# Weighing the attention values: one head over the whole array, or four heads in 32 columns each

### Which function is being tuned?

```python
k = x @ Wk                                   # x: 8 x 512 x 128, k and v: 8 x 512 x 16
v = x @ Wv
q = jnp.einsum('btc,qcd->bqtd', x, Wq)       # 8 heads
wei = jnp.einsum('bqtd,bsd->bqts', q, k) * c ** (-0.5)
wei = jnp.where(causal, wei, -jnp.inf)
wei = jax.nn.softmax(wei, axis=-1)
out = jnp.einsum('bqts,bsd->btqd', wei, v).reshape(b, t, -1)
return out @ Wp + bp
```

### What was edited?

`va` becomes 32 columns wide (16 values, 16 ones) and is the same for all heads. A head's product goes to 32 partitions of `p_o`, and four heads are multiplied in turn, block by block, once all four are cut. `ex` has a place for each of the 8 heads, where two took turns. ScalarE copies the whole bank once to `pob`, and SyncE sorts it with 8 transfers of 16 partitions into `ob` and `ob_den`. The places of the weighing, of `sums`, `invert`, `normalise`, `split_out` and `output` in the order of their engines move. The pieces not shown are the sizes of `ex` and `pob`, the declaration of the semaphores, the single copy in `values` where there were eight, and `cut_future`, now in two calls of two blocks each.

```diff
-            va = sb("va", [P, 2, NQ, J, P])
+            va = sb("va", [P, 2, J, 2 * DH])
...
-                pool.memset(va[:], 0.0).then_inc(s_pm, 1)
-                pool.wait_ge(s_pm, 4)
-
-                for hd in range(NQ):
-                    one = (64 if hd < 4 else 0) + DH * (hd % 4)
-                    pool.memset(va[:, :, hd, :, one:one + DH], 1.0)
+                pool.memset(va[:, :, :, DH:2 * DH], 1.0)
...
+                    with sp.Fori(0, N) as n:
+                        for half in range(2):
+                            sp.wait_ge(s_po, 2 * n + half + 2)
+                            for j in range(HALF):
+                                row = DH * (HALF * half + j)
+                                sp.dma_start(ob[row:row + DH, :],
+                                             pob[32 * j:32 * j + DH, half, :]).then_inc(s_cp[half], 16)
+                                sp.dma_start(ob_den[row:row + DH, :],
+                                             pob[32 * j + DH:32 * j + 2 * DH, half, :]).then_inc(s_cp[half], 16)
...
-                    def weigh(n, par, hd):
-
-                        pe.wait_ge(s_cut, n * NQ + hd + 1)
-                        if hd % HALF == 0:
-                            pe.wait_ge(s_po, 2 * n + hd // HALF + 1)
+                    def weigh(n, par, half):
+
+                        pe.wait_ge(s_cut, n * NQ + HALF * (half + 1))
+                        pe.wait_ge(s_po, 2 * n + half + 1)
                         for b in range(J):
-                            last = nc.tensor.matmul(p_o[:, b * P:T], va[:, par, hd, b, :],
-                                                    ex[:, hd % 2, COL[b]:COL[b] + WID[b]],
-                                                    start=(hd % HALF == 0 and b == 0),
-                                                    stop=(hd % HALF == HALF - 1 and b == J - 1))
+                            for j in range(HALF):
+                                last = nc.tensor.matmul(p_o[32 * j:32 * j + 32, b * P:T], va[:, par, b, :],
+                                                        ex[:, HALF * half + j, COL[b]:COL[b] + WID[b]],
+                                                        start=b == 0, stop=b == J - 1)
                         last.then_inc(s_pv, 1)
...
-                            if hd > 0:
-                                weigh(n, par, hd - 1)
-                            elif before:
-                                weigh(n - 1, 1 - par, NQ - 1)
+                            if hd == HALF:
+                                weigh(n, par, 0)
+                            if hd == 0 and before:
+                                weigh(n - 1, 1 - par, 1)
...
-                            if hd == 5 and before:
+                            if hd == 6 and before:
                                 output(n, n - 1, "o")
...
-                        nc.scalar.activation(ob[num, :], p_o[num, :], ACT.Copy)
-                        nc.scalar.activation(ob_den[num, :], p_o[den, :], ACT.Copy).then_inc(s_po, 1)
+                        nc.scalar.activation(pob[:, half, :], p_o[:], ACT.Copy).then_inc(s_po, 1)
...
-                            if hd == HALF:
+                            if hd == HALF + 1:
                                 sums(n, 0)
...
-                        dve.wait_ge(s_po, 2 * n + 3)
+                        dve.wait_ge(s_cp[0], 2 * HALF * 16 * (n + 1))
+                        dve.wait_ge(s_cp[1], 2 * HALF * 16 * (n + 1))
...
                         stack(n, f, fp, "q1")
                         maxima(f, 0)
-                        if before:
-                            invert(n - 1, 1)
                         stack(n, f, fp, "q2")
                         maxima(f, 1)
                         if before:
-                            normalise(n - 1)
+                            invert(n - 1, 0)
                         maxima(f, 2)
                         stack(n, f, fp, "q3")
+                        if before:
+                            invert(n - 1, 1)
                         maxima(f, 3)
                         if before:
+                            normalise(n - 1)
+                        maxima(f, 4)
+                        if before:
                             split_out(n - 1)
```

More of the change, by code:

```diff
@@ L1211, in two_block_kernel @@
             mT = sb("mT", [P, 2, T], F32R)
-            ex = sb("ex", [P, 2, 3 * T])
+            ex = sb("ex", [P, NQ, 1280])
+            pob = sb("pob", [P, 2, T])
             ob = sb("ob", [P, T])
@@ L1262, in two_block_kernel @@
             s_po = sem("t_sums_copied")
+            s_cp = [sem("t_sums_sorted_0"), sem("t_sums_sorted_1")]
             s_rd = sem("t_reciprocal")
@@ L1274, in cut_future @@
                         pool.sem_inc(s_go, 1)
-                        first = ex[:, hd % 2, :].rearrange("p (b t) -> p b t", b=3)[:, :, 0:P]
+                        first = ex[:, hd, 0:2 * T].rearrange("p (b t) -> p b t", b=2)[:, :, 0:P]
                         pool.affine_select(out=first, in_=first, compare_op=ALU.is_ge, fill=0.0, base=0,
-                                           pattern=[[0, 3], [1, P]], channel_multiplier=-1)
-                        other = ex[:, hd % 2, COL[3]:COL[3] + P]
+                                           pattern=[[0, 2], [1, P]], channel_multiplier=-1)
+                        other = ex[:, hd, 2 * T - P:2 * T + P].rearrange("p (b t) -> p b t", b=2)
                         pool.affine_select(out=other, in_=other, compare_op=ALU.is_ge, fill=0.0, base=0,
-                                           pattern=[[1, P]], channel_multiplier=-1).then_inc(s_cut, 1)
+                                           pattern=[[0, 2], [1, P]], channel_multiplier=-1).then_inc(s_cut, 1)
                     with pool.Fori(0, N) as n:
@@ L1284, in _ @@
                             cut_future(n, hd)
+                @block.sync
+                def _(sp):
+                    with sp.Fori(0, N) as n:
[7 more added lines that the diff above has]
+                                             pob[32 * j + DH:32 * j + 2 * DH, half, :]).then_inc(s_cp[half], 16)
                 @block.tensor
@@ L1420, in _ @@
                     turn(N - 1, 1, front=False)
-                    weigh(N - 1, 1, NQ - 1)
+                    weigh(N - 1, 1, 1)
                     output(N - 1, N - 1, "last")
@@ L1442, in exp @@
                         act.wait_ge(s_ss, n * NQ + hd + 1)
-                        act.wait_ge(s_pv, n * NQ + hd + 1)
-                        nc.scalar.activation(ex[:, hd % 2, 0:1280], p_st[:, 0:1280], ACT.Exp, scale=SCALE).then_inc(s_ex, 1)
+                        act.wait_ge(s_pv, 2 * n + hd // HALF + 1)
+                        nc.scalar.activation(ex[:, hd, :], p_st[:, 0:1280], ACT.Exp, scale=SCALE).then_inc(s_ex, 1)
                     def sums(n, half):
-                        num = slice(64 * half, 64 * half + 64)
-                        den = slice(64 - 64 * half, 128 - 64 * half)
-                        act.wait_ge(s_pv, n * NQ + HALF * (half + 1) + 2)
+                        act.wait_ge(s_pv, 2 * n + half + 3)
                         act.wait_ge(s_at, n + 1)
-                        nc.scalar.activation(ob[num, :], p_o[num, :], ACT.Copy)
-                        nc.scalar.activation(ob_den[num, :], p_o[den, :], ACT.Copy).then_inc(s_po, 1)
+                        nc.scalar.activation(pob[:, half, :], p_o[:], ACT.Copy).then_inc(s_po, 1)
                     def store(n, m, what):
@@ L1464, in turn @@
                                 high(n, "k")
+                            if front and hd <= 3:
+                                high(n, f"q{hd}")
                             if hd == 0 and before:
                                 sums(n - 1, 1)
-                            if front and hd <= 3:
-                                high(n, f"q{hd}")
                             if front and hd == 4:
                                 copy(n, "v", vT[:])
-                            if hd == HALF:
+                            if hd == HALF + 1:
                                 sums(n, 0)
-                            if hd == 5 and before:
+                            if hd == 6 and before:
                                 store(n, n - 1, "o")
@@ L1515, in values @@
                         dve.wait_ge(s_pa, use(n, "vt") + 1)
[L1516 to L1520, removed]
+                        nc.vector.tensor_copy(va[:, fp, :, 0:DH],
+                                              p_a[:].rearrange("p (j c) -> p j c", j=J)[:, :, 0:DH]).then_inc(s_pad, 1)
                     def maxima(f, hd, p_s=p_s):
@@ L1564, in turn @@
                         stack(n, f, fp, "q0")
-                        if before:
-                            invert(n - 1, 0)
                         stack(n, f, fp, "q1")
                         maxima(f, 0)
-                        if before:
-                            invert(n - 1, 1)
                         stack(n, f, fp, "q2")
@@ L1573, in turn @@
```

(9 more changed lines are left out.)

### What did one profiled run look like?

One profiled execution on the slowest core, in us unless ns is written; L12 is line 12 of the kernel. 1 busy time (PEld: TensorE's weight loads), 2 busy tenths in 40 slices (PEclk: granted clock), 3 DMA queues, 4 the chain that ended last, 5 costly groups with the idle time before them and its releaser, 6 DMA issues. The chain is left out here.

```text
span 1337.7 us, 17180 instructions
## 1 busy us (share of the span) xinstructions
PE 1158.8 (87%) x5107; PEld 873.1 (65%) x5107; DVE 1007.9 (75%) x1655; ACT 734.9 (55%) x976; POOL 338.9 (25%) x365
## 2 busy tenths in 40 slices
PE   3378836999999999965799999999987799999998
PEld 2145425888888888843466666666656688888886
DVE  7579956899899989987556556655662489999997
ACT  2369966887887888842133343343342455555553
POOL 2000003555555555532011111111121111111110
PEclk9679967999999999976599999999997899999999
DMA  3010010000000000000000000000004000000000
GB/s 81 5 60 0 0 46 18 0 1 0 0 0 0 0 0 0 0 6 1 0 1 1 1 1 0 0 0 0 0 1 117 1 0 9 8 8 8 8 8 16
DMA packets 26903, 13.56 MB, mean 10 GB/s; under 512 B 8696, under 2 KB 25840, under 8 KB 26864
## 3 DMA queue, kind: packets, MB, share of 16 engines
q1 hardware_dynamic: 26864, 13.08, 3.5%
HBM read 10.98 MB, written 2.10 MB: 10 GB/s over the span
## 5 line engine op out<-in xcount | busy, mean ns | idle before, releaser
L995 POOL PARTITION_BROADCAST e_gb<-e_rows x192 | 260.6, 1359 | 557.4 <-DVE e_hg L920 214.4
L916 DVE TENSOR_TENSOR hg<-hg,e_gb 128x1024 f32<-128x1024 f32 x128 | 170.9, 1336 | 40.1 <-ACT hg L873 24.6
L873 ACT ACTIVATE hg<-e_p_up,b1T 128x512 f32<-128x512 f32 x256 | 162.5, 687 | 69.6 <-PE e_p_up L73 67.7
L934 DVE TENSOR_TENSOR e_g_lo<-hg,e_g_hi 128x1024 fp32r<-128x1024 f32 x128 | 156.1, 1220 | 4.3 <-ACT e_g_hi L883 2.5
L1364 PE MATMUL p_o<-ex,va 128*128 128x512 f32 (+3 forms) x512 | 152.0, 440 | 1.6 <-ACT ob_den L1453 1.5
L873 ACT ACTIVATE e_hg<-e_p_up,bT 128x512 f32<-128x512 f32 x128 | 81.2, 686 | 125.1 <-PE e_p_up L73 113.1
L1444 ACT ACTIVATE ex<-p_st 128x1280 f32<-128x1280 f32 x64 | 79.3, 1238 | 120.4 <-PE p_st L1354 119.7
L883 ACT ACTIVATE e_g_hi<-hg 128x1024 fp32r<-128x1024 f32 x128 | 135.7, 1060 | 3.9 <-DVE hg L916 3.9
L1525 DVE TENSOR_REDUCE mxs<-p_s 128x1 f32<-128x128 f32 x240 | 101.0, 484 | 46.4 <-PE p_s L1319 46.3
L1364 PEld LDWEIGHTS p_o<-ex,va 128*128 128x128 f32 x512 | 94.3, 192 | 55.2 <-issue 33.7
L1276 POOL TENSOR_SCALAR_AFFINE_SELECT ex<-ex 128x384 f32<-128x384 f32 x64 | 34.2, 535 | 336.0 <-ACT ex L1444 336.0
(11 more groups left out here) (333 smaller groups left out, 2469.5 us busy)
## 6 DMA issues: line engine op xcount, KB each, us to landing
xres<-in_L_attn_x_dram SPq DMA_DIRECT2D x8, 256.0 KB, 5.0
hg<-in_L_ffn_w_dram SPq DMA_DIRECT2D x1, 2048.0 KB, 8.4
w_raw<-in_L_ffn_w_dram SPq DMA_DIRECT2D x4, 512.0 KB, 6.0
out_dram<-xres SPq DMA_DIRECT2D x8, 256.0 KB, 2.3
wr<-in_L_ffn_W_dram SPq DMA_DIRECT2D x1, 1024.0 KB, 5.5
az<-in_L_ffn_A_dram SPq DMA_DIRECT2D x12, 32.0 KB, 3.6
wg_raw<-in_L_attn_W_g_dram SPq DMA_DIRECT2D x1, 288.0 KB, 3.4
br<-in_L_ffn_B_dram SPq DMA_DIRECT2D x2, 128.0 KB, 5.8
```

The costliest lines, as they stand in the source:

```text
L873: last = nc.scalar.activation(h[:, e % 2, c, :], p_up[:, e % B, c, :], act_fn, bias=bias_up[:, e, c:c + 1])
L916: nc.vector.tensor_tensor(g[:, e % 2, :, :], h[:, e % 2, :, :], gb[:, e % 2, :].unsqueeze(1).broadcast_to([P, 2, T]), ALU.mult).then_inc(s ...
L934: nc.vector.tensor_tensor(g_lo[:, e % BUFS, :, :], g[:, e % 2, :, :], raw(g_hi[:, e % BUFS, :, :]), ALU.subtract).then_inc(s_lo, 1)
L995: pool.partition_broadcast(gb[:, e % 2, :], rows_in[row:row + 1, (e // ROWS) % 2, :], channels=P).then_inc(s_gb, 1)
```

### How long did it take before?

| | us |
|---|---|
| median of 3 runs | 1333.46 (1332.51 to 1334.73) |
| profiled execution, span | 1337.7 |
| TensorE busy in matmuls | 1158.8 (87%) |
| VectorE busy | 1007.9 (75%) |
| ScalarE busy | 734.9 (55%) |
| GpSimd busy | 338.9 (25%) |
| first and last start of a weighing matmul | 670.3, 998.5 |

### What was predicted before the run?

The prediction took TensorE as the attention loop's limit, with a second chain close behind. From 1333.5 us it took 31 us for seven sequences and 5 for the last, added 3 for transfers: 1300 us, within 1275 to 1332.

### What happened to the run time?

New time over old: 0.9921, so faster.

The kernel after takes 1323.66 us (median of 4 runs, 1321.34 to 1326.92), the kernel before 1333.57 us in the same comparison (4 runs, 1332.51 to 1334.73). The ratio is 0.9921, with a 95% interval of 0.9900 to 0.9942: about 10 us faster, where 33 us were forecast.

What follows compares the result with a forecast made beforehand.

Steps and rivals of the forecast that it cites:

- That weighing would cost TensorE less: Attention loop: four heads on different array columns overlap by a factor of two, gaining about 9 us of TensorE per sequence.
- That not all of it would count, because scores and maxima alternate: Attention loop: eight heads at 3.1 us need 25 us, so the period becomes about 39 us, 4.5 us less.
- an estimate of 10 us around them: Each sequence, before the first score and after the last maximum: 10 us of copies, projections and placing.
- two hold-ups by weighing: Score and maxima chain: weighing four heads at a stretch holds it up twice per sequence, by about 2 us each.
- The forecast's way to the other side: Weighing: 32-column matmuls don't overlap, 1 us lost per sequence, about 1344 us with the final transfers; slower given 0.09.
- That the clock would stay at 1.00 as in the profile of before: Attention loop: terms came from rows with TensorE busy 32.68 of 35 us at full granted clock; no change was forecast.
- That the transfers would cost 3 us, at the end: Sorting transfers: start several microseconds before their reader in the loop, stand open only at the end, about 3 us back.
- The gain of 5 us on the last sequence: Last sequence of the attention loop, without a next sequence to prepare: 5 us gained.

### Why was the prediction right or wrong?

The kernel gained 10 us and not 33, for two causes of about the same size: in the attention loop TensorE lost clock, and at the end the sorting transfers stood open. With unread matmuls in TensorE's waits the kernel took 1310.0 us instead of 1323.7; without the transfers it took 1308.2 us; with both, 1298.0 us. That this lies next to the forecast of 1300 us is partly luck, since the forecast had 3 us for the transfers and nothing for a loop that starts 5 us or more earlier.

A turn is the time that the attention loop takes for one sequence. Six turns are compared in the traces; the end is the stretch behind them, a seventh turn and the last sequence up to its last output.

**That weighing would cost TensorE less: right, and more so than forecast.** The forecast took a factor of two, since each f32 product is two matmuls on the same columns. Four heads take 2.36 us, where one took 2.32 us: nearly a factor of four. In all, weighing went from 152.0 to 40.4 us of TensorE, 14 us less for each sequence where 9 were forecast. The two matmuls of a product do take turns, but four heads do so side by side: in the trace four matmuls start within 0.02 us and the next four 0.45 us later. With the same matmuls head by head the four heads take 6.94 us and the kernel 1383.7 us. The Trainium skill, in "TensorEngine Tiling (Array Packing)", section "Key Properties", says that different tiles load and multiply in parallel; the trace agrees, with eight loads within 0.16 us and 32 matmuls in 2.36 us.

**That not all of it would count, because scores and maxima alternate: right, its size partly by luck.** The forecast was a turn of 39 us in place of 43.7, added up from 25 us for eight heads, an estimate of 10 us around them and 4 us for two hold-ups by weighing. It was right for a TensorE at full speed: with unread matmuls, which bring the clock to 0.97, the turn is 39.3 us, and 38.9 us where the clock is 1.00. The parts are others: in such a turn the eight heads need 27 us and the rest 12 us. A weighing among the scores holds them up by 0.5 us and not 2, and a reciprocal on VectorE between two maxima adds 1.5 us that the forecast didn't have. The forecast's way to the other side, matmuls that don't overlap, put the loss by bunched weighing at 1 us per sequence and the time at 1344 us; that was far too low. Head by head, with overlap for a part still left, the turn was 49.0 us, 5.2 us longer than before.

**That the clock would stay at 1.00 as in the profile of before: wrong, and it was never said.** This is the step that failed. All terms came from rows at full clock, where TensorE was busy for 32.7 of 35 us. After the change it is busy for 33.9 of 42.9 us in one turn and is granted 0.63 over the 18 us in which it waits for the maxima; the same matmul goes from 0.49 to 0.80 us. Over six turns the clock is 0.88, and 0.99 before the change. The turn is 41.5 us, 2.3 us shorter than before and not 4.5. Over seven turns that is 16 us instead of 31. Unread matmuls, which take no work off any engine, bring the clock back to 0.97 and the turn to 39.3 us. The Trainium skill, in "TensorE: Matmul & The Clock Gate", section "HAM oscillation — how this bites in real kernels", tells of such a case: pauses for DMA between bursts of matmuls bring the clock down, and the next burst starts slow. The trace agrees that a burst after a wait starts slow, with 0.80 us for 0.49. Here the waits are for VectorE, and they are short: 1.8 us for the one in which the clock fell in this turn, 3.3 us for one in the turn before it.

VectorE takes part in this. With reciprocals of 8 columns instead of 256 the kernel took 1300.1 us, the turn 39.4 us at a clock of 0.91 over the six turns (0.94 from 700 to 900 us). One of these turns ran at a clock of 1.00 and took 37.2 us, against 38.9 us at that clock with full reciprocals: about 1.7 us of a turn is VectorE's own chain, whatever the clock. The same reciprocal makes one of the waits of TensorE longer. How the 23.6 us of that run divide between the chain, the clock and the end isn't settled beyond that; the unread matmuls show that 13.6 us come back without shortening VectorE's work.

**That the transfers would cost 3 us, at the end: right in place, mis-sized.** They are exposed twice, not once, by 6.4 us each, and leaving them out shortens the end by 12 us. The forecast counted them once; but the last sequence but one has no following turn to hide in either, and ScalarE waits 5.95 us in the last sequence for what stands behind it, VectorE's reciprocals included. Nor did it count that the last of eight transfers on one queue is issued 4.3 us after the first, ahead of its own 1.9 us. The gain of 5 us on the last sequence isn't seen either. Without the transfers the end is 72.7 us against 78.1 before, and some 2.7 us of these 5.4 are the shorter seventh turn (41.0 us), so at most about 3 us are left for the last sequence. With unread matmuls in the seventh turn and in the last sequence too, the clock of the end goes from 0.78 to 0.86 and the end from 84.9 to 83.7 us; what a full clock would give back there stays open. The end was forecast 2 us shorter and became 9 us longer (6.8 us longer with a seventh turn that became 2.3 us shorter).

**What the forecast left out, in its favour: the loop starts 8.7 us earlier.** 5.2 us of it lie ahead of the first copy of a projection, and there the cause is the wide fill of GpSimd, which the narrow weights don't need: a fill of 7.0 us held four VectorE instructions for 7.28 us, which take 1.10 us without it. With a fill of that size put back, that copy was back at 622.6 us, as before, from 617.5 us. What the kernel gains by it wasn't resolved (1326.9 us, an interval that overlaps that of after). The other 3.5 us lie in the stretch that prepares the first sequence, 43.8 us long before and 40.3 us after, at a granted clock of 0.50 and 0.60. No run tested them. VectorE has 0.9 us less to do there, since the values are copied once and not eight times, and the rest may not be the change's: in variants of the kernel after that run this stretch alike it takes from 38.9 us, at a clock of 0.65, to 41.9 us, at 0.54.

In sum, for the traces: 9 us gained ahead of the loop, 16 us in seven turns, 9 us lost at the end and 1 us gained behind it make 17 us; the timed runs show 10 us of them.

### What carries over to other kernels?

Work taken off TensorE can come back as waiting, and the waiting can cost clock. Before you count a gain by rows at full clock, ask what TensorE will wait for afterwards, and price the chain at half speed too; unread matmuls in the gaps tell in one run what the clock costs. Independent matmuls of 32 output columns are worth placing side by side, but their order counts: two in a row on the same columns did no harm here, eight in a row lost most of it. Work gathered into one stretch holds up whatever alternates on the same engine, so the stretch has to be short: 2.4 us cost little here, 6.9 us cost more than the whole gain. A transfer that is hidden in a loop stands open wherever the loop has no next turn, and several small ones on one queue last as long as their issues together and the landing of the last.

### What did the runs show of the hardware?

- Two matmuls in a row on the same 32 columns, then two on the next 32, overlap nearly fourfold: 32 in 2.36 us, a factor of 3.9 against 4 times 2.32 us. With eight in a row on the same columns it is a factor of 1.3 (6.94 us).
- TensorE started matmuls for other columns ahead of the program's order: with the heads one after the other, the next head's first matmul started at 881.65 us and the last three of the head before it at 881.86, 882.08 and 882.19 us.
- An f32 weight load of 32 columns takes 110 ns, one of 128 columns 190 ns (medians), so narrow loads aren't four times as short.
- A fill of GpSimd stopped VectorE's subtract-multiply instructions (f32, 128 x 128) wholly: 7.28 us for 1.10 us of work. The Trainium skill, "SBUF — State Buffer", section "SBUF: two separate sides", describes the port pair of the two as an exclusive lock held for the full instruction. The trace agrees: VectorE was held for about 6.2 us, until a fill of 7.0 us that had started 0.4 us earlier was over.
- 32 unread matmuls in each turn raised TensorE's granted clock in the loop from 0.88 to 0.97 and made the kernel 13.6 us faster.
